# Down products by token tile, a transposed low-rank part, and earlier keys and queries in one fused network kernel

### What is the reference?

```python
def _L0_ffn_ref(x, gate_q, gate_scale, gate_A, gate_B, ..., down_q, down_scale, down_A, down_B):
    def _qlinear(x, q, scale, A, Bm):          # I = 1376, R = 32
        w = (q.astype(jnp.float32) - Q_ZERO) * (scale * Q_STEP)[:, None]
        y = jnp.einsum('bsh,oh->bso', x, w)
        return y + LR_SCALE * (x @ A @ Bm)
    ...   # down(silu(gate(x)) * up(x)), each of the three a _qlinear
def _L1_xattn_ref(q, k, v, start_pos, mask):   # 32 heads of 16, 8 groups of keys and values
    scores = jnp.einsum('bsgrd,btgd->bgrst', xq, xk) / math.sqrt(HEAD_DIM)
    probs = jax.nn.softmax((scores + mask).astype(jnp.float32), axis=-1)
    out = jnp.einsum('bgrst,btgd->bsgrd', probs, xv)
...
x = x + _L0_ffn_ref(_layernorm(x, axis=-1), ...)
x = x + _L1_xattn_ref(_layernorm(x, axis=-1), ctx_1024, ctx_1024, 0, mask_SxS2_ff0)
x = x + _L1_ffn_ref(_layernorm(x, axis=-1), ...)        # base product plus experts: mixture(0)
x = x + _L2_xattn_ref(...) ; x = x + _L2_ffn_ref(...)   # rat(1), mixture(1)
x = x + _L3_xattn_ref(_layernorm(x, axis=-1), ctx_1024, ctx_1024, 0, mask_SxS2_ff0)   # cross(1)
```

### What does the change do?

The down products go tile by tile (`down(t, f0, f1)`, one bank each). Their low-rank part is one product per block with `dA` as weights, which comes out transposed. Between the halves of the down products PE transposes the keys (`context(n)`). Queries are written straight into their slots, batch 0 before the loop, batch 1 inside it; tile 3's norm moves into the loop too. The scale of the scores moves from the norm to the keys. `gA` and `uA` become rounded parts like the other products, `xh` and `xl` are taken from PSUM, and buffers and loads move accordingly.

```diff
 # PE
-                pe.wait_ge(*xnT_ok(2, NT))
+                pe.wait_ge(*xhl_ok(0, NT))
+                pe.wait_ge(*al_ok(0, 1))
                 for m, n in enumerate(("gA", "uA")):
                     for c in range(DC):
-                        mm = pe.matmul(ps[0:3 * R0, 5 + 2 * m, :], v(n)[:, c, :], xnT[:, c, :], ...)
+                        for p, part in enumerate(("xh", "xl")):
+                            mm = pe.matmul(ps[:, 5 + 2 * m, :], v(n)[:, c, :], v(part)[:, c, :], ...)
...
-                pe.wait_ge(*hp_ok(0, F0))
+                pe.wait_ge(*lc_ok(0, F0 - 1))
                 for f in range(F0):
                     pe.wait_ge(*hl_ok(0, f + 1))
-                    for t in range(NT):
-                        for p, part in enumerate(("hh", "hl")):
-                            pe.matmul(ps[:, t, :], lhsT, v("di")[0:w, f, :], ...)
-                            mm = pe.matmul(ps[:, 4, t * P:t * P + 2 * R0], lhsT, v("dA")[0:w, f, :], ...)
...
+                    for p, part in enumerate(("hh", "hl")):
+                        mm = pe.matmul(ps[0:3 * R0, 5, :], v("dA")[0:w, f, :], v(part)[0:w, f, :], ...)
+                mm.then_inc(ud_ok.sem, 1)
+                down(0, 0, F0)
                 pe.wait_ge(*uds_ok(0, 1))
                 for t in range(NT):
+                    pe.matmul(ps[:, LBANK[t], :], v("udh")[:, t * P:(t + 1) * P], v("dB")[:, :], ...)
+                    mm = pe.matmul(ps[:, LBANK[t], :], v("udh")[0:R0, t * P:(t + 1) * P], v("dBlo")[:, :], ...)
+                half = F0 // 2
+                down(1, 0, half)
+                pe.wait_ge(*xl_ok(0, 2))
+                context(0)
+                down(1, half, F0)
+                context(1)
+                down(2, 0, half)
+                context(2)
+                down(2, half, F0)
+                context(3)
+                down(3, 0, half)
+            def down(t, f0, f1):
+                for f in range(f0, f1):
+                    for p, part in enumerate(("hh", "hl")):
+                        mm = pe.matmul(ps[:, FBANK[t], :], v(part)[0:w, f, t * P:(t + 1) * P], v("di")[0:w, f, :], ...)
+                if f1 == F0:
+                    mm.then_inc(d_ok.sem, 1)
...
-                pe.wait_ge(*qst_ok(k, 3))
+                if k == 0:
+                    pe.wait_ge(*xl_ok(0, NT))
                 turn(0, qt_ok)                      # waits for batch 0's query slots alone
+                if k == 0:
+                    down(3, F0 // 2, F0)
+                    pe.wait_ge(*kx_ok(0, XG))
                 scores(0)
...
+                pe.wait_ge(*fin_ok(k, NT))          # ahead of the loop over j
 # DVE, cross(k): norm of all tiles, qh and the low parts of all queries give way to
+                finished(0)                         # x plus the down (k = 0) or base product of the tile
+                measured(0)                         # bn_stats, bn_aggr
+                if k == 0:
+                    normalised(0)
+                finished(1)
+                measured(1)
+                if k:
+                    normalised(0)
+                normalised(1)
+                high(0, 0)                          # rounded queries of batch 0, one head in two each
+                high(0, 1)
+                low(0, 0)
+                low(0, 1)
+                finished(2)
+                measured(2)
+                normalised(2)
+                finished(3)
                 for m in range(AHEAD):
                     maxima(m)
                 for j in range(NJ):
                     ...
+                    if j == 3:
+                        measured(3)
+                    if j == 6:
+                        normalised(3)
+                    if j in (7, 8):
+                        high(1, j - 7)
+                    if j in (9, 10):
+                        low(1, j - 9)
 # ACT, cross(k): four copies of all query heads give way to two of batch 0, and two of batch 1 at j = 14
```

More of the change, by code:

```diff
@@ L130, in sbuf_map @@
               ("sc3", [P, 2, NT], F32), ("isc3", [P, 2, NT], F32), ("route", [P, 12, NT, E], F32))
-    low = max(lay(mix, ("gA", [P, DC, 3 * R0], F32), ("uA", [P, DC, 3 * R0], F32),
-                  ("gB", [3 * R0, I0], F32R), ("uB", [3 * R0, I0], F32R),
-                  ("dA", [P, F0, 2 * R0], F32R), ("gsc", [P, 2, F0], F32), ("dsc", [P, D], F32)),
+    low = max(lay(mix, ("gA", [P, DC, 4 * R0], F32R), ("uA", [P, DC, 4 * R0], F32R),
+                  ("gB", [4 * R0, I0], F32R), ("uB", [4 * R0, I0], F32R),
+                  ("dA", [P, F0, 3 * R0], F32R), ("gsc", [P, 2, F0], F32)),
               lay(mix, ("mst", [P, MB, S], F32)),
@@ L165, in sbuf_map @@
                          ("xh", [P, DC, T], F32R), ("xl", [P, DC, T], F32R)))
-    lay(low, ("gBraw", [3 * R0, I0], F32), ("uBraw", [3 * R0, I0], F32), ("dAraw", [P, F0, R0], F32),
-        ("dBraw", [3 * R0, D], F32))
-    lay(at["xn"], ("us", [3 * R0, 2, T], F32R), ("ug", [3 * R0, 2, T], F32))
+    lay(low, ("gBraw", [4 * R0, I0], F32), ("uBraw", [4 * R0, I0], F32), ("dAraw", [P, F0, R0], F32),
+        ("dBraw", [3 * R0, D], F32), ("gAraw", [P, DC, 3 * R0], F32), ("uAraw", [P, DC, 3 * R0], F32))
@@ L176, in sbuf_map @@
[L176 to L183, removed]
@@ L184, in sbuf_map @@
-    lay(at["xnT"], ("qh", [P, NT, D], F32R))
+    lay(at["gp"], ("udh", [3 * R0, T], F32R), ("udf", [3 * R0, T], F32), ("dsum", [P, D], F32))
+    assert lay(at["wl"], ("dBlo", [R0, D], F32R), ("dsc", [P, D], F32)) <= at["pos"]
+    assert lay(at["xh"], ("kx", [P, XG // 2, B * S2], F32R)) <= high
+    assert lay(low, ("vx", [P, B * KT, XG, SLOT], F32), *[("px%d" % i, [P, 2, 2 * S], F32) for i in range(4)],
+               ("qm0", [P, 2 * S], F32R), ("qm1", [P, 2 * S], F32R), ("ox0", [P, 2, S], F32), ("ox1", [P, 2, S], F32),
+               ("on", [P, QT * 2 * XR, XD], F32), ("rden", [P, QT * 2 * XR], F32)) <= at["kx"]
@@ L186, in sbuf_map @@
+    half = lay(high, ("qst", [P, NT, XH, XSLOT], F32)) - high
+    lay(high, ("ch", [P, B * KT, CD], F32R))
+    assert lay(high + half // 2, ("kst", [P, B * KT, XG, XSLOT], F32)) <= high + half
+    assert lay(at["xnT"], ("qt0", [P, 2 * S], F32R), ("qt1", [P, 2 * S], F32R), ("junk", [P, 2, S2], BF16),
+               ("mh", [P, QT, 4], F32R)) <= at["ctx"]
     assert lay(low, ("inter", [P, NT, I3], F32), ("iqT", [P, F3, T], F32R)) <= high
@@ L302, in program @@
         chi_ok = signal("chi_ok", 1)
-        xhl_ok = signal("xhl_ok", 1)
+        ah_hi = signal("ah_hi", 1)
+        al_ok = signal("al_ok", 1)
+        xhl_ok = signal("xhl_ok", NT)
         la_ok = signal("la_ok", 1)
@@ L320, in program @@
         dlo_ok = signal("dlo_ok", 1)
-        kst_ok = signal("kst_ok", 2)
+        xl_ok = signal("xl_ok", NT)
+        fin_ok = signal("fin_ok", NT)
+        kst_ok = signal("kst_ok", 1)
+        kh_ok = signal("kh_ok", 1)
         vx_ok = signal("vx_ok", 1)
@@ L325, in program @@
         kx_ok = signal("kx_ok", XG)
-        qh_ok = signal("qh_ok", 1)
-        qst_ok = signal("qst_ok", 3)
+        qh_ok = signal("qh_ok", B)
+        ql_ok = signal("ql_ok", B)
+        qd_ok = signal("qd_ok", B)
+        qp_ok = signal("qp_ok", B)
         mhi_ok = signal("mhi_ok", 1)
@@ L386, in program @@
         DBANK = [0, 2, 1, 3]
+        FBANK = [1, 3, 0, 2]
+        LBANK = [4, 6, 7, 5]
         @block.sync
@@ L428, in _ @@
             sp.wait_ge(*m3_ok(0, 1))
-            for n in ("gA", "uA", "gsc"):
-                sp.dma_start(v(n)[:, :, :], a[n]).then_inc(ff_in.sem, 16)
+            sp.dma_start(v("gsc")[:, :, :], a["gsc"]).then_inc(ff_in.sem, 16)
+            sp.wait_ge(*x_ok(0, 1))
+            for n in ("gA", "uA"):
+                sp.dma_start(v(n + "raw")[:, :, :], a[n]).then_inc(fa_in.sem, 16)
+            for n in ("gBraw", "uBraw"):
+                sp.dma_start(v(n)[0:3 * R0, :], a[n]).then_inc(ff_in.sem, 16)
+                sp.dma_start(v(n)[3 * R0:4 * R0, :], a[n][0:R0, :]).then_inc(ff_in.sem, 16)
+            sp.dma_start(v("dBraw")[:, :], a["dBraw"]).then_inc(ff_in.sem, 16)
+            sp.dma_start(v("dAraw")[:, :, :], a["dAraw"]).then_inc(ff_in.sem, 16)
             sp.dma_start(v("dsc")[:, :], a["dsc"].partition_broadcast(P)).then_inc(ff_in.sem, 16)
[L433 to L436, removed]
             def mix_weights(k):
@@ L749, in feed0 @@
                 transposes(2, xn, xn_ok, 1)
-                pe.wait_ge(*xnT_ok(2, NT))
-                pe.wait_ge(*ff_in(0, 16 * 8))
+                pe.wait_ge(*xhl_ok(0, NT))
+                pe.wait_ge(*al_ok(0, 1))
                 for m, n in enumerate(("gA", "uA")):
                     for c in range(DC):
-                        mm = pe.matmul(ps[0:3 * R0, 5 + 2 * m, :], v(n)[:, c, :], xnT[:, c, :], start=(c == 0),
-                                       stop=(c == DC - 1))
+                        for p, part in enumerate(("xh", "xl")):
+                            mm = pe.matmul(ps[:, 5 + 2 * m, :], v(n)[:, c, :], v(part)[:, c, :],
```

(160 more changed lines are left out.)

77 lines of the change are left out of this document (30 added, 47 removed).

### Where does the old version spend its time?

How to read it: one execution, slowest core, us unless ns; L and a number is a source line. 1 busy time by engine, 2 the same in 40 slices (tenths; PEclk the granted TensorE clock), 3 DMA queues, 4 the chain that set the end, 5 groups by cost and what they waited for, 6 DMA issues and landing times.

```text
span 909.2 us, 13603 instructions
## 1 busy us (share of the span) xinstructions
PE 726.7 (80%) x5220; PEld 462.2 (51%) x5220; DVE 532.1 (59%) x1235; ACT 429.7 (47%) x594; POOL 232.2 (26%) x355
## 2 busy tenths in 40 slices
PE   4888590998955999997978858465799999469888
PEld 3664460586842444443657536242344444149777
DVE  5665849654075666663577274765566666454671
ACT  3684542465023666665123763510376666423431
POOL 6023313333041000101530521332000100326631
PEclk9856596799966999999987867768599999769989
DMA  9901001100021000000020000002200000024301
GB/s 222 376 3 30 0 1 33 30 1 1 1 77 43 1 2 2 1 3 1 1 82 1 1 0 1 0 0 80 82 2 2 1 2 2 1 81 133 111 1 46
DMA packets 19207, 33.15 MB, mean 36 GB/s; under 512 B 3092, under 2 KB 12712, under 8 KB 18888
## 3 DMA queue, kind: packets, MB, share of 16 engines
q1 hardware_dynamic: 19144, 32.30, 11.1%
HBM read 31.24 MB, written 1.05 MB: 36 GB/s over the span
## 4 chain that ended last, share of the span: by engine, by line
PE 67%; DVE 19%; ACT 6%; POOL 4%; issue 3%; DVEq 0%; POOLq 0%; ACTq 0%
PE ps L856 8%; PE ps L844 8%; PE ps L881 6%; PE ps L996 5%; PE ps L833 5%; PE ps L769 5%; PE ps L867 4%; PE ps L787 3%; PE ps L951 3%; PE ps L1018 3%; DVE xn L1395 2%; PE ps L689 2%; PE ps L707 2%; DVE stats L1404 2%; PE ps L578 1%
## 5 line engine op out<-in xcount | busy, mean ns | idle before, releaser
L1702 DVE CUSTOM_DVE_ANT_0 junk<-ps,mask_q 128x512 bf16<-128x512 f32 x256 | 166.5, 688 | 88.3 <-PE ps L844 88.3
L1295 ACT ACTIVATE px<-ps 128x1024 f32<-128x1024 f32 x128 | 131.0, 1024 | 50.0 <-PE ps L867 46.3
L474 PE MATMUL ps<-identr,xn 128*128 128x128 f32 x128 | 30.9, 389 | 92.6 <-DVE xn L1395 48.8
L844 PE MATMUL ps<-kx,qt 50*128 50x512 f32 x256 | 80.0, 528 | 4.4 <-DVE qst L1702 3.0
L856 PE MATMUL ps<-mask,ident 128*32 128x512 bf16 x1024 | 80.3, 391 | 0.0
L881 PE MATMUL ps<-px,vx 128*32 128x256 f32 x1024 | 77.5, 379 | 1.1 <-ACT px L1295 1.1
L474 PEld LDWEIGHTS ps<-identr,xn 128*128 128x128 f32 x128 | 20.9, 197 | 102.1 <-DVE xn L1395 53.1
L1945 POOL CAST mh<-qst 128x8 fp32r<-128x8 f32 x32 | 6.1, 192 | 243.6 <-DVE qst L1702 243.6
L1982 POOL TENSOR_TENSOR wlo<-wraw,whi 128x1792 fp32r<-128x1792 f32 (+2 forms) x13 | 50.8, 3931 | 58.7 <-ACT whi L1060 58.7
L833 PE MATMUL ps<-identr,qst 128*128 128x128 f32 x256 | 45.5, 304 | 23.6 <-ACT qst L1060 20.7
L867 PE MATMUL ps<-qm,kx 50*128 50x512 f32 x256 | 60.0, 408 | 0.0
(11 more groups left out here) (288 smaller groups left out, 1600.4 us busy)
## 6 DMA issues: line engine op xcount, KB each, us to landing
wraw<-in_wg SPq DMA_DIRECT2D x4, 896.0 KB, 5.9
wraw<-in_wu SPq DMA_DIRECT2D x4, 896.0 KB, 6.1
mw<-in_mw SPq DMA_DIRECT2D x2, 1552.0 KB, 6.4
wraw<-in_wd SPq DMA_DIRECT2D x4, 768.0 KB, 4.5
gq<-in_gq SPq DMA_DIRECT2D x4, 688.0 KB, 15.5
uq<-in_uq SPq DMA_DIRECT2D x4, 688.0 KB, 18.4
dq<-in_dq SPq DMA_DIRECT2D x3, 768.0 KB, 21.5
mst<-in_maskT SPq DMA_DIRECT2D x4, 512.0 KB, 10.9
```

Source lines behind the costliest of these rows:

```text
L474: mm = pe.transpose(ps[:, 4 + t, c * P:(c + 1) * P], src[:, t, c * P:(c + 1) * P], ident)
L844: pe.matmul(ps[:, 4 + h, :], v("qt%d" % (u % 2))[rows(h), p * S + qt * P:p * S + (qt + 1) * P], kx[rows(h), gp, b * S2:(b + 1) * S2], star ...
L1295: act.activation(v("px%d" % (j % 4))[:, :, :], ps[:, bank:bank + 2, :], ACT.Exp)\
L1702: dve.tensor_tensor_reduce(v("junk")[:, h, :], ps[:, 4 + h, :], v("mask_q")[:, qt, :], 1.0, -3.0e38, ALU.add, ALU.max, qst[:, b * QT + qt, ...
```

### How long did it take before?

| | us |
|---|---|
| median of three runs (lowest, highest) | 916.43 (913.18, 916.89) |
| the profiled execution: its own time, its span | 911.33, 909.2 |
| busy: PE, DVE, ACT, POOL | 726.7, 532.1, 429.7, 232.2 |
| chain that ended last: PE, DVE, ACT, POOL, issue | 67%, 19%, 6%, 4%, 3% |

### What was predicted before the run?

The prediction took the changed stretch to alternate between PE's down products and serial DVE and ACT work. Savings of 28 + 7 + 2 less 4 made 33 us: 883 us, 8 times in 10 between 874 and 895.

### Did it help?

Faster: a run takes 3.6% less time than it did.

The changed kernel takes 881.28 us (median of four runs, 878.93 to 885.45) against 914.80 (four runs, 911.79 to 916.89) beside it: a ratio of 0.964, 95% interval 0.959 to 0.970, or 33.5 us less.

A forecast was written before the change was run, and what follows sets the result against it.

The forecast's parts named there:

- the start of the first maxima 28 us earlier: Before the first cross attention's loop: maxima start near 254 instead of 283 us, counted as 28 us saved.
- the eight products with `dB`: In PE's stream after gate and up: 8 products at 0.23 us each, 1.9 us together.
- the 32 key transposes: In PE's stream after gate and up: far narrower than the products, estimated at 5 us.
- the first batch's queries be ready by 250 us: Condition for the 28 us: two tiles' norm, rounding and two copies done by 250, their products ending near 239.
- The second cross attention was to start 7 us sooner: Wait from last base product to first score falls from 17.8 to about 11 us: 7 saved.
- The loops were to lose 4 us: Tile 3's norm and batch 1's rounding enter both loops; DVE stalls PE perhaps 2 us in each.
- The strongest way to the other side: DVE's insertions break the maxima's lead; 64 steps of both loops lose 0.3 us each: about 918 us; slower: chance 0.02.
- The step that failed: Gate and up's low-rank products: 9.43 us to between 3.7 and 7.4, plus 0.7 waiting for last xl: 2 saved.
- The sum of 33 us: Whole kernel: 28 + 7 + 2 - 4 = 33 us saved, giving 883 us.

### Why the forecast held, and where a step failed

The main cause: between the end of gate and up and the loop of the first cross attention, PE used to stop for serial work of the other engines, and now that work lies under the products; and there is less work left in that stretch. It fell from 75.1 to 47.9 us: 27.2 of the 30.8 us by which the stages of the two profiled executions differ. Runs that undo the change in parts show what the 27.2 consist of, about half and half:

- Hidden work, 14.4 us. With the key transposes and the first queries' preparation put back behind all down products the stretch was 59.4 us and the kernel took 892.8: hiding the chain of adds, norm, rounding and copies is worth 11.5. With the transposed low-rank product put last as well the stretch was 62.3 us and the kernel took 895.6: its place is worth 2.9. With the key transposes alone put behind the products the stretch was 48.4 and the kernel took 879.7: hiding these was not what counted.
- Less to do, 12.9 us, which are there with nothing hidden. The down products kept PE busy for 25.5 us instead of 31.7: the 64-column product beside each 512-column one is replaced by 22 wide ones in all, and 1.8 us went that the old products lost to the lower clock at their start (granted 0.55 in 222.6 to 226.4 us, 1.00 behind). PE stood 2.5 us less around them, since products of earlier blocks no longer wait for the last block. And the serial chain behind them took 24.9 us instead of 28.8, mostly because fewer queries are rounded and copied before the loop (2.1 us in the chain instead of 5.2). No run separates these three; they are read from the traces.

Point by point:

- The forecast put the start of the first maxima 28 us earlier, from PE's new stream of products at 0.23 us and two DVE passes. (Its own figures, 254 us instead of 283, make 29.) Relative to the end of the last low-rank pair of gate and up it moved from 64.1 to 37.1 us, 27.0. The mechanism held, and the size came near by terms that offset: the eight products with `dB` were put at 1.9 us and took 3.2, as seven of them followed each other at 0.43 us instead of 0.23; the ten products behind them took 4.08 us instead of 2.31 at a lower clock, which the sum did not have; the 32 key transposes were put at 5 and took 3.5.
- It asked that the first batch's queries be ready by 250 us, 31.0 us after the end of the last low-rank pair of gate and up, before PE needs them. They were, barely: ScalarE's second copy ended 31.7 us after that pair (259.33), and PE began turning them 0.6 us later.
- The second cross attention was to start 7 us sooner: from the last base product to the first mask product of the loop it went from 29.7 to 21.8 us, 7.9. No run isolates this; it is read from the two traces.
- The loops were to lose 4 us to tile 3's norm and the second batch's rounding. They went from 132.3 and 132.3 us to 133.8 and 132.2. The second carries the same insertions and lost nothing, so they stalled PE for next to nothing where 2 us a loop had been guessed; the first loop began with 7.4 us at PE's lower clock (granted 0.50) instead of 3.9 before. DVE, busy 80.7 of the 126.3 us of the changed first loop that ran at the full clock, had room for the insertions. The strongest way to the other side, a lead of the maxima that breaks, did not happen.
- **The step that failed**: "the low-rank products of gate and up drop from 9.43 us ... to between 3.7 and 7.4 by the clock, plus 0.7 of waiting: 2 saved". The products did take 5.8 us. But the stage grew from 21.8 to 23.9 us and the blocks behind it from 41.9 to 43.2: 3.4 lost instead of 2 saved. The forecast worked out the products and passed over the moved loads, whose wait it put at nothing. Four of the low-rank loads used to be issued early; now one is, and nine wait for the end of the first layer, 2.4 MB whose last landed 12.4 us after it. ScalarE waited for that last one, the broadcast scale, before it rounded the low-rank weights of the down products or those that the first block needs, `gB` and `uB`. PE then stood 4.45 us, its clock fell (0.56 in 184.5 to 188 us, right behind the wait) and the next block cost 5.17 instead of 3.72 us. With the first block waiting for its own two matrices alone, and the same loads, the stage took 19.4 us, the next block 3.71 and the kernel 875.0: without the wait the 2 us saved are there.

The Trainium skill ("TensorE: Matmul & The Clock Gate", section "What's actually happening") says that the throttled state is the default and that activity releases it. This trace agrees for that wait: granted 0.56 in 184.5 to 188 us, behind the 4.45 us of standing, then 1.00. It does not show the same for the fall to 0.62 described in the last section, in which PE counted as busy throughout.

The sum of 33 us was near the measured 33.5 partly because misses offset: 5.4 us too hopeful at gate and up, 2.6 too cautious in the loops, about 1 too hopeful at the first start and 1 too cautious at the second. That they offset was luck. Put in as measured, the terms give 30.3 us; the profiled pair, without the 5.3 us of its first layer, differs by 30.8. The 3 us up to the medians are within the spread of the runs (5.1 us before, 6.5 after): the profiled execution before lay 3.5 us under its median, the one after 4.2 above it.

### What carries over to other kernels?

Look for the stretch in which the busiest engine waits for a serial chain, and ask which tile's chain can start while the products of the next still run; order the products by the unit that the chain needs (here the token tile), so that the first unit is done early. What only fills the same engine's own time, such as the key transposes here, gains little by being moved there. When a change moves loads, follow each semaphore that counts them: a wait for all of them holds the first use back to the last landing.

### What did the runs show of the hardware?

PE's granted clock also fell without PE standing still. In the changed kernel PE is busy throughout 242.0 to 246.5 us, and the clock is 0.62:

```profile
242.00:246.50 4.50, 4.50 (x15) 3.53 (x15) 4.17 (x7) 0.00 (x0) 0.00 (x0) 0.62 0.00 0
246.50:250.00 3.50, 3.50 (x21) 2.94 (x20) 1.17 (x4) 1.09 (x2) 0.81 (x2) 1.00 0.00 0
```

Just before it lie the eight products with `dB`, of 96 and 32 rows in turn, at a granted 1.00. Seven of the eight took 0.43 us from start to start, those with 96 rows too, where the 128-row products around them took 0.23: the load of the weights began together with its own product, and among the 128-row products one product ahead. The ten down products behind them took 4.08 us instead of 2.31. In the kernels with the queries, the keys or both put behind the products the clock fell at the same place too (0.57, 0.55 and 0.56 in the 4 us behind the eight products); in the kernel whose first block waits for its own two matrices alone it did not (1.00 in 235 to 239 us after the same eight). What decides it stays open.

DVE's normalisation of a 128x512 tile took 0.55 us alone, but 2.12 where POOL was clearing slots with memsets (kernel with keys and queries put behind the products; start us, us, engine, line):

```profile
271.27 0.95 POOL L2030 MEMSET qst<- 128x1024 f32 x1
271.36 2.12 DVE L1741 TENSOR_SCALAR xn<-x,mv,rstd 128x512 f32<-128x512 f32 x1 [1.00 <-POOL rstd L1930]
272.16 0.90 POOL L2035 MEMSET vx<- 128x960 f32 x1
272.99 0.21 POOL L2036 MEMSET vx<- 128x64 f32 x1
273.08 1.28 POOL L2037 COPY vx<-ctx 128x1024 f32<-128x1024 f32 x1
```

It ended 0.28 us after the last of the three memsets. In the kernel with the low-rank part last the same pass took 2.12 us too, and in the kernel before 1.98 twice, beside one memset of 1.80: each time it ended 0.28 us after the memsets.

The Trainium skill ("SBUF — State Buffer", section "SBUF: two separate sides") says that the pair of SBUF ports which DVE and GpSimd share is locked for a whole instruction, and that the loser blocks; this holds for DVE's operations in a mode that uses two ports, or with two SBUF inputs against a GpSimd operation that reads. The trace agrees as far as it goes: 1.6 us more for this pass, which ends with POOL's memsets. In which mode the pass runs, no run here shows.
